# A fused attention and mixture-of-experts layer: ranked blocks of 512 tokens, scattered straight to the output

**Profile.** How to read it: one execution, slowest core, us unless ns; L and a number is a source line. 1 busy time by engine, 2 the same in 40 slices (tenths; PEclk the granted TensorE clock), 3 DMA queues, 4 the chain that set the end, 5 groups by cost and what they waited for, 6 DMA issues and landing times. The chain is left out here.

```text
span 2403.1 us, 61230 instructions; the slowest of 8 cores (2346.7 to 2403.1 us)
## 1 busy us (share of the span) xinstructions
PE 2077.0 (86%) x24392; PEld 1319.9 (55%) x24405; DVE 727.9 (30%) x1755; ACT 1423.9 (59%) x1655; POOL 290.0 (12%) x374
## 2 busy tenths in 40 slices
PE   5889989899989999999998967798889888896568
PEld 3566655565655556665655634555555555455443
DVE  5776354454452232232232221300000000001116
ACT  5678976677768788878877879612321233214520
POOL 0000000000001200000000010121111111113321
PEclk9999999999999999999999989899999999995559
DMA  9757799999858999999989588599999999971269
GB/s 263 243 184 189 115 178 210 209 192 215 177 113 195 224 145 179 177 150 168 164 141 167 117 211 106 90 216 174 269 274 228 234 258 272 266 153 56 77 181 333
DMA packets 103347, 451.31 MB, mean 188 GB/s; under 512 B 19792, under 2 KB 20384, under 8 KB 78624
## 3 DMA queue, kind: packets, MB, share of 16 engines
q0 software_dynamic: 50800, 239.34, 56.3%
q1 hardware_dynamic: 52272, 208.05, 28.7%
HBM read 645.23 MB, written 148.11 MB: 330 GB/s over the span
## 5 line engine op out<-in xcount | busy, mean ns | idle before, releaser
L697 ACT ACTIVATE apt<-pss 128x1024 bf16<-128x1024 f32 (+1 forms) x1120 | 1096.0, 1005 | 307.5 <-PE pss L572 250.7
L1209 ACT ACTIVATE mhs<-mph,mb 128x384 bf16<-128x384 f32 x416 | 233.3, 579 | 541.4 <-PE mph L1128 510.2
L1128 PE MATMUL mph<-mxt,pool 128*128 128x0 bf16 x3328 | 301.5, 234 | 76.5 <-ACT mhs L1209 41.0
L625 PE MATMUL psj<-pool 128*128 128x128 bf16 x4096 | 308.9, 222 | 12.4 <-DVE pool L779 5.6
L1128 PEld LDWEIGHTS mph<-mxt,pool 128*128 128x128 bf16 x3328 | 234.2, 100 | 143.2 <-issue 108.5
L617 PE MATMUL psj<-pool 128*128 128x512 bf16 x1024 | 302.5, 393 | 7.4 <-DMA pool<-xnt_sp 3.8
L625 PEld LDWEIGHTS psj<-pool 128*128 128x128 bf16 x4096 | 234.8, 99 | 107.9 <-issue 104.0
L572 PE MATMUL pss<-aqt,akt 64*128 64x512 bf16 (+3 forms) x1280 | 223.0, 362 | 45.0 <-ACT apt L697 32.5
L591 PEld LDWEIGHTS pso<-avp,apt 128*128 128x128 bf16 x4352 | 193.8, 99 | 118.4 <-issue 74.2
L591 PE MATMUL pso<-avp,apt 128*128 128x65 bf16 x4352 | 233.2, 196 | 28.4 <-DVE apt L802 10.6
L591 PEld LDWEIGHTS pso<-pool,apt 128*128 128x128 bf16 x4352 | 195.4, 97 | 88.7 <-issue 30.4
(11 more groups left out here) (149 smaller groups left out, 1433.7 us busy)
## 6 DMA issues: line engine op xcount, KB each, us to landing
pool<-xnt_sp SPq DMA_DIRECT2D x78, 1024.0 KB
w1qb<-w1q POOLq DMA_DIRECT2D x128, 512.0 KB
pool<-x_str SPq DMA_DIRECT2D x66, 512.0 KB, 9.5
ysort_sp<-pool SPq DMA_DIRECT2D x39, 512.0 KB
xnt_sp<-pool SPq DMA_DIRECT2D x16, 1024.0 KB, 7.7
w2qb<-w2q POOLq DMA_DIRECT2D x32, 512.0 KB
OT<-x_str SPq DMA_DIRECT2D x30, 512.0 KB, 6.3
xsort_sp<-OT SPq DMA_DIRECT2D x39, 256.0 KB, 12.1
```

The source lines that it names most:

```text
L625: ins = t.matmul(ps[:, a * 128:(a + 1) * 128], xt[:, cd, a * 128:(a + 1) * 128], wv[:, cd, 256:384], start=(cd == 0), stop=(cd == 7))
L697: s.activation(PT[u % NPT][:].rearrange("p (h q) -> p h q", h=2)[:, :, 0:n], ps_s[u % 2][:].rearrange("p (h q) -> p h q", h=2)[:, :, 0:n], ...
L1128: ins = t.matmul(ps_h[nh % 2][:, 0:CB].shape_from_register(tok), w1s[q][:, dc * 1024 + ffc * 128:dc * 1024 + ffc * 128 + 128], xsT[:, dc * ...
L1209: s.activation(hsl[:, ffc * CB:(ffc + 1) * CB], ps_h[nh % 2][:, 0:CB], AF.Silu, bias=b1blk[b % 2][:, ffc:ffc + 1]).then_inc(s_silu, 1)
```

**Timings so far.**

| what | value |
|---|---|
| median of 3 runs | 2418.73 us (2414.48 to 2492.78) |
| profiled execution | 2404.68 us, span of its slowest core 2403.1 us |
| spans of the eight cores | 2346.7 to 2403.1 us, granted clock 0.934 to 0.948 |
| TensorE busy | 2077.0 us (86%) |
| ScalarE busy | 1423.9 us (59%) |
| VectorE busy | 727.9 us (30%) |

**Task.**

```python
xn = layernorm(x)                                   # x: (2, 8192, 1024)
# 16 heads of 64, causal inside blocks of seq_len 8192
attn = softmax(mask(q @ k.T / sqrt(1024))) @ v @ w_o
# mixture of experts on the same xn
r = xn * rsqrt(mean(xn * xn) + 1e-6) * rms_w
scores = softmax(r @ gate_w.T)                      # 8 experts
e, s = argmax(scores), max(scores)
ye = silu(r @ W1[e] + b1[e]) @ W2[e] + b2[e]        # 1024 -> 4096 -> 1024, of the top expert only
out = x + attn + ye * s
```

**Modification.**

- Blocks hold 512 slots, so 11 suffice, and they are ranked by their number of tokens. The rank bounds the size: room for 512, 512, 512, 512, 409, 341, 292, 256, 192, 128 and 64 tokens, in 4, 4, 4, 4, 4, 3, 3, 2, 2, 1 and 1 groups of 128. SiLU covers a block's room. In the last three, 2, 4 or 8 of the 32 W1 groups share a PSUM bank, and W2's pieces come in between W1's.
- A table of each slot's token is made on the chip by one run of matmuls. Rows are gathered by it straight from the unsorted copy, and each block's result is added to gathered rows of x plus attention and scattered to the output. The sorted copy, its zero fill and the last phase's gather are gone.
- W_o of 12 chunks is done inside the eighth pair, and of 4 at the start of the block phase, with x added and the sum stored in DRAM.
- From the second pair on, attention's units go two by two: scores of two, then values of two.
- W2 is cut by output half and quarter of its rows. It always comes as f32: its bf16 copy is gone. Block 0's W2 isn't loaded ahead of the block phase.
- The routing's VectorE steps are spread over 28 slots three apart, the loads of the first pair's weights don't wait, and statistics for group 1 are made at once.

```diff
@@ -19,11 +19,16 @@
 TOWN, NCH = 2048, 16
 NG = 16
 NPAIR = 8
-CB = 384
+CB = 512
 NSUB = CB // 128
 NB = (TOWN + 8 * (CB - 1)) // CB
-NXS = NB * NSUB
+CAPS = [min(CB, TOWN // (r + 1)) if r < 8 else (TOWN - CB * (r - 7)) // 8 for r in range(NB)]
+SUBS = [-(-c // 128) for c in CAPS]
+KOF = [sum(SUBS[:r]) for r in range(NB + 1)]
+NXS = KOF[NB]
+HPB = [1 if r < 8 else CB // CAPS[r] for r in range(NB)]
 NJ = -(-TOWN // CB)
+W2_ORDER = [(0, 1, 2, 3) if r < 8 else (0, 2, 1, 3) for r in range(NB)]
...
+            pairs.append(range(a, a + k))
+            a += k
+        for k, us in enumerate(pairs):
+            self.slots[u0 + us[0]].score = us
+            self.slots[u0 + (us[0] + LAG if us[0] < per else pairs[k + 1][-1] if k + 1 < len(pairs) else n + 1)].value = us
         tend = [u0 + u for u in range(n) if U[u].last]
 
...
-        for c_ in range(NXS):
-            self.slots[u0 + per + 4 + 5 * c_].items.append(("zero", c_))
...
+        o7 = u0 + per * (NPAIR - 1)
+        e7 = [s + LAG + 4 for s in tend[4 * (NPAIR - 1):]]
+        half = [[("O", dn, tc, a) for dn in range(2) for a in range(4)] for tc in range(NW7)]
+        spread(e7[0], e7[2], [it for h_ in half[:8] for it in h_])
+        spread(e7[2], o7 + per, [it for h_ in half[8:] for it in h_])
...
                 w.wait_ge(s_pj, P.fin[P.use_last[NG * (NPAIR - 1) - 1]] + 1)
+                g_.dma_start(wob, w_o_in).then_inc(s_wol, 16)
+                for k in range(SUBS[0]):
+                    w.wait_ge(s_pjev, P.nth[("M", 0, 0)])
+                    w.wait_ge(s_hs[0], 16 * (NCH // 2))
+                    w.wait_ge(s_hs[1], 16 * (NCH // 2))
+                    w.wait_ge(s_xri, NXG)
+                    g_.indirect_dma_start(xsr[k], None, xs2_sp[:, :],
+                                          IndirectOffsetOnAxis(tok_of[:, k:k + 1], 0),
+                                          bounds_check=last_tok, oob_is_err=False).then_inc(s_xt[k], 16)
                 for i in range(4):
-                    w.wait_ge(s_xsc[i], 16 * (NCH // 4))
+                    w.wait_ge(s_cast[i], 16 * (NCAST // 4))
                 for q in range(4):
                     g_.indirect_dma_start(W1S[q], None, w1qb[:, :],
                                           IndirectOffsetOnAxis(wi32[:, q * NB:q * NB + 1], 0),
                                           bounds_check=last_row, oob_is_err=False).then_inc(s_gw1[q], 16)
-                last_half = g_.to_reg(NE * 1024 - 1)
-                for q in range(2):
-                    for h in range(2):
-                        g_.indirect_dma_start(W2S[q][:, h * 4096:(h + 1) * 4096], None, w2q[:, :],
-                                              IndirectOffsetOnAxis(wh32[h][:, q * NB:q * NB + 1], 0),
-                                              bounds_check=last_half, oob_is_err=False).then_inc(s_gw2[q][h], 16)
-                for k in range(NC2B - NC2L):
...
+                    elif kind == "O":
+                        w.wait_ge(s_wol, 16)
+                        w.wait_ge(s_pjev, P.nth[("T", NPAIR - 1, g // 4)])
+                        for cd in (2 * a, 2 * a + 1):
+                            ins = t.matmul(ps[:], OT[:, cd * TOWN + g * 128:cd * TOWN + (g + 1) * 128],
+                                           wob[:, cd * D + p * 512:cd * D + (p + 1) * 512],
...
                 for sl in P.slots:
-                    if sl.u is not None:
-                        scores(sl.u)
+                    for u in sl.score:
+                        scores(u)
                     for it in sl.items:
                         if it[0] in P.last_of:
                             piece(it)
-                    if sl.pv is not None:
-                        values(sl.pv)
+                    for u in sl.value:
...
+                    step(v.tensor_tensor(r3, n_b, n_a, ALU.is_equal))
+                    step(v.tensor_tensor(r3, r3, tri, ALU.mult))
+                    step(v.tensor_tensor(q3, n_b, n_a, ALU.is_gt))
+                    step(v.tensor_tensor(r3, r3, q3, ALU.add))
+                    step(v.reduce_sum(rank[:], r3, axis=AX.X))
+                    step(v.tensor_tensor(r3, blk_at.unsqueeze(2).broadcast_to([128, NB, NB]),
+                                         rank[:].unsqueeze(1).broadcast_to([128, NB, NB]), ALU.is_equal))
+                    yield
...
-        w2s = W2S + [Em(nc.sbuf_tensor(f"mw2{i}", [128, 8 * 1024], BF16))[:] for i in range(2, 4)]
+        w2s = [Em(nc.sbuf_tensor("mw20", [128, 8 * 1024], BF16))[:], W2S[1], OT[:, 8 * D:16 * D], W2S[0]]
         b1blk = [Em(nc.sbuf_tensor(f"mb1{i}", [128, 32], F32)) for i in range(2)]
...
+        FIN = [OT[:, i * 2 * D:(i + 1) * 2 * D].bitcast(F32) for i in range(NF)]
+        rest, part = FIN[0], FIN[1].bitcast(BF16)[:, 0:D]
         ps_h = [Em(nc.psum_tensor(f"mph{i}", [128, 512], F32)) for i in range(2)]
-        ps_y = [Em(nc.psum_tensor(f"mpy{i}", [128, 1024], F32)) for i in range(NSUB)]
-        PW = [[ps_y[i][:, dn * 512:(dn + 1) * 512] for dn in range(2)] for i in range(NSUB)]
-        PW.append([ps_h[0][:], ps_h[1][:]])
-        NPW = len(PW)
+        ps_y = [Em(nc.psum_tensor(f"mpy{i}", [128, 512], F32)) for i in range(NYB)]
+
...
             @blk.sync
             def _(sy):
...
+                def gather_x(b):
+                    for i in range(SUBS[b]):
+                        k = KOF[b] + i
+                        if k >= NXG:
+                            g_.wait_ge(s_xtp, k - NXG + 1)
+                        g_.indirect_dma_start(xsr[k % NXG], None, xs2_sp[:, :],
+                                              IndirectOffsetOnAxis(tok_of[:, k:k + 1], 0),
+                                              bounds_check=last_tok, oob_is_err=False).then_inc(s_xt[k % NXG], 16)
+
+                def gather_attn(b):
+                    if b == 0:
+                        g_.wait_ge(s_b2, B2_STEPS)
+                        for i in range(NXO):
+                            g_.wait_ge(s_axs[i], 16 * (NCH // NXO))
+                    for i in range(SUBS[b]):
+                        k = KOF[b] + i
+                        if k >= NF:
+                            g_.wait_ge(s_os[k % NF], 16 * (k // NF))
+                        g_.indirect_dma_start(FIN[k % NF], None, attnx_sp[:, :],
+                                              IndirectOffsetOnAxis(tok_of[:, k:k + 1], 0),
+                                              bounds_check=last_tok, oob_is_err=False).then_inc(s_ag[k % NF], 16)
+
+                def scatter_out(b):
+                    for i in range(SUBS[b]):
+                        k = KOF[b] + i
+                        g_.wait_ge(s_fin, y_of(b, 1, i) + 1)
+                        g_.indirect_dma_start(out_t[:, :], IndirectOffsetOnAxis(tok_of[:, k:k + 1], 0),
+                                              FIN[k % NF], None, bounds_check=last_tok,
+                                              oob_is_err=False).then_inc(s_os[k % NF], 16)
...
-                g_.dma_start(wob, w_o_in).then_inc(s_wol, 16)
-                g_.wait_ge(s_w2d, 8 * NB)
...
-                for tc in range(NCH):
-                    if tc >= NYG:
-                        g_.wait_ge(s_yx, tc - NYG + 1)
...
+                def w2_phase(b, piece):
                     wide = sh[b % 2][1:]
-                    if q == 0:
...
-                            t.wait_ge(s_yev, NSUB * b)
...
+                            t.wait_ge(s_fin, y_of(b, dn, SUBS[b] - 1) - NYB + 1)
                         t.wait_ge(s_b2, B2_STEPS)
                         t.wait_ge(s_eo, b + 1)
-                        for i in range(NSUB):
-                            for dn in range(2):
-                                t.matmul(ps_y[i][:, dn * 512:(dn + 1) * 512].shape_from_register(wide[i]),
-                                         eoh[b % 2][:], b2s[:, dn * 512:(dn + 1) * 512].shape_from_register(wide[i]),
-                                         start=True, stop=False)
-                    for ffc in range(8):
...
-                        for i in range(NSUB):
-                            for dn in range(2):
-                                w = ffc * 1024 + dn * 512
...
+                for b in range(NB):
+                    if b >= 8:
+                        w1_phase(b, (0, 1))
+                        w2_phase(b, 0)
+                        w1_phase(b, (2,))
+                        w2_phase(b, 2)
+                        w1_phase(b, (3,))
+                        w2_phase(b, 1)
+                        if b + 1 < NB:
+                            for i in range(SUBS[b + 1]):
+                                turn_x(b + 1, i)
+                            extents(b + 1)
+                        w2_phase(b, 3)
+                        continue
+                    w1_phase(b, range(4))
+                    w2_phase(b, 0)
+                    for i in range(min(2, SUBS[b + 1])):
+                        turn_x(b + 1, i)
+                    w2_phase(b, 1)
+                    for i in range(2, SUBS[b + 1]):
```

(164 more changed lines are left out.)

455 lines of the change are left out of this document (222 added, 233 removed).

**Outcome.** The changed kernel takes 2299.74 us as the median of four runs (2257.71 to 2459.92), and before takes 2416.61 us beside it. The profiled execution took 2257.71 us, its cores 2203.5 to 2255.9 us, with a granted clock of 0.947 to 0.960. Core 3, shown before with 2403.1 us, now has 2250.5 us.

What follows compares the result with a forecast made beforehand. TensorE was to bound attention (ScalarE its eighth pair), DMA the blocks with tokens, descriptors and small matmuls the remaining empty ones. 2419 - 112 - 72 + 18 + 14 + 35 - 35 = 2267, less 12: 2255 us, range 2195 to 2320.

Steps and rivals of the forecast that it cites:

- empty blocks: Behind the blocks with tokens: two of five go, three left take 17 us each, 51 for 163, a gain of 112.
- last phase: End of the kernel, 84 us: only a finish and a scatter, about 12 us, stay, a gain of 72.
- W_o of 12 chunks in the eighth pair: Attention's eighth pair: about 45 us of matmuls into some 25 us of room, about 18 lost.
- W_o of 4 chunks ahead of block 0: Start of the block phase: four chunks of W_o ahead of block 0 cost 14 us.
- W2 all in f32, and block 0's not loaded ahead: Blocks with tokens: f32 first quarter costs 6 us more per block from the third, block 0 lacks W2; 35 lost.
- attention's units in pairs: Attention: pairing halves TensorE's switches between scores and values, 0.03 to 0.05 us a unit for 840 units, about 35 gained.
- earlier start, shorter waits within a block: Kernel start and waits inside blocks: together some 12 us more gained.
- The feared starving of ScalarE: Attention, slow case: two score buffers starve ScalarE in pairs of units, 0.15 us on 980 units, 147 us; slower 0.01.

**Why the total came out right and four of its terms did not.**

The forecast was 2255 us; the changed kernel took 2258 us in its profiled execution, and the median of all runs, 2300 us, lay within the range. The total was right, but by terms that cancelled, which is luck where their sizes are concerned. What each term was to gain (with a minus, to lose), and what was measured, in us:

| term | forecast | measured |
|---|---|---|
| empty blocks | 112 | about 75 |
| last phase | 72 | about 74 |
| W_o of 12 chunks in the eighth pair | -18 | -14 |
| W_o of 4 chunks ahead of block 0 | -14 | -14 |
| W2 all in f32, and block 0's not loaded ahead | -35 | 19 |
| attention's units in pairs | 35 | 0 |
| earlier start, shorter waits within a block | 12 | not separated |
| sum | 164 | 140, of 155 |

**The main cause.** The kernel got faster mostly because less stands behind the last block with tokens. On core 3 that was 246 us before (163 of empty blocks, 83 of last phase) and is 96 us now; on the mean of the cores it fell by 151 us, and the whole by 148. Runs bear out the first part: with all empty blocks left out, the kernel before took 144 us less (in an execution whose attention happened to be 17 us longer, so about 161) and the changed one 87 us less, so the change took some 75 us of them. The last phase went whole, as its sums are now made block by block and W_o earlier. Second comes the bf16 copy of W2's first quarter, whose removal alone took the kernel before to 0.984, 38 us, by way of attention.

**Empty blocks: forecast 17 us for each of the three that stay, and a gain of 112 us; the term most mis-sized.** The 17 us were put together from SiLU, small matmuls and descriptors. Three cost 87 us, 29 each, and the gain is about 75. Part of what was left out shows between cores: on cores 4 to 7 the three took 55 us from the first to the last SiLU, on cores 0 to 3 81 to 83 us, with the same instructions. On core 3 ScalarE stood still there for 26 us in four stretches of up to 12 us with no releaser on its own core; on core 4 there is no such stretch. So fewer columns and fewer exchanges did buy something: from one empty block's first SiLU to the next it is 27 to 28 us on core 4 before, and 24 and then 20 after. But the time of the kernel is that of its slowest core. The rest of an empty block is a chain across TensorE and ScalarE, with TensorE at half clock (0.52) and busy for 54 of 96 us, ScalarE for 27, and a DMA share of 0.06.

**Last phase: forecast 72 gained.** It went from 83 us to none. The last block's own finish and scatter stay: they are in what is left of the 96 us when the 87 of the empty blocks are taken away, about 9 us, so about 74 were gained. Right.

**W_o: forecast 18 lost in the eighth pair and 14 ahead of block 0.** With all of it moved out of the pair, attention ended 14 us earlier on the mean of the cores (25 on core 3), and the matmuls of the 4 chunks took 14 us. Doing 12 chunks in the pair is worth 24 us against doing all at the start of the blocks. Right in kind and near in size.

**W2 in f32 and block 0 without its W2: forecast 35 lost for both; the sign of the first was wrong.** The forecast counted 6 us more in each block from the third, for six blocks with tokens, which is already 36, so its sum had no room for block 0. Blocks did take 80 to 85 us instead of 74 to 78 on core 3, from the fourth on, when the copy alone was removed. What was left out is what the copy cost while it was made. DMA was full with it, and attention's last exponential came 31 us sooner on the mean of the cores without it (47 on core 3); the second and third block took 61 and 62 us on core 3 instead of 80 and 76. The net was 38 us gained. In attention DMA had a share of 0.99, and it was read as harmless since TensorE was busy for 381 of 400 us. But TensorE wasn't at its pace there: from 1000 to 1200 us core 3 ran 2501 matmuls with the casts and 2640 without.

Loading W2's first half in the block phase then cost 21 us on the mean (25.6 on core 3). With both edits on the kernel before, the blocks with tokens took 630 us on the mean instead of 609, in the changed kernel 650, at a DMA share of 0.97 on core 3. So half of the 41 us comes from these two; the rest wasn't separated; candidates are the larger blocks and the traffic of rows, which the forecast took to be about equal. Against before, both together are a gain of 19 us (0.992) and not a loss of 35.

**Pairing: forecast 35 gained; measured nothing.** With units one by one the changed kernel took 0.9346 of before, with pairs 0.9358, well within the intervals. The forecast took TensorE's switches between a unit's scores and its values for lost time; with half as many the pace was the same. The feared starving of ScalarE, put at 147 us, did not come either: with pairs attention ended 2 us later on the mean of the cores.

**What stays open.** Without W_o and without the casts of W2, attention ends another 33 us earlier on the mean of the cores than with the copy alone removed (1452 against 1485 us). Candidates are the zero fill and the scatter of x, gone from attention, W1's casts in pieces of twice the length, the routing's steps spread out and the earlier first loads. They were not separated. In every profiled execution with empty blocks the cores of one die were 33 to 48 us longer than those of the other, without empty blocks 13 us before and 5 after. ScalarE's stops without a releaser (core 3 of the changed kernel: 76.4 us in the block phase, none on core 4) are found on the longer die; what makes them isn't known.

**What to carry to other kernels.**

Copying weights to a cheaper type while "nobody needs DMA" has a price of its own: put what each copy takes of all DMA engines beside what it saves, and look at the DMA share of the stage that hosts it. Price a block without work by what one takes on the slowest core (here 29 us) rather than by adding up its instructions (here 17), and take blocks out. Where DMA is full from the first block, a load moved behind the start costs nearly its full length, even if a later block pays. And look at all cores before one core of two executions is compared: here that difference was 47 us on one core and 31 on the mean.

**What the runs showed of the hardware.**

- Packets take longer when the DMA engines are full. With eight more casts in 330 us the software queue's share rose by 73 us of all 16 engines, while the hardware queue, whose work was the same, took 20% more time for each MB on the mean of the cores (28% on core 3). So a difference of shares is no more than an upper bound for what the casts themselves need (9 us each, where an estimate with the others' slowing taken off gives 4 or 5).
- TensorE stopped in the middle of eight matmuls without waits, for 2.72 us, while the DMA engines were full. Such gaps without a releaser added up to 39 us in the two largest lines of attention before, 15 us with the casts of W2 gone, and 7 us in the two largest of the changed kernel (core 3). They come at the same few places in every 256 instructions of TensorE: all 127 of over 1 us, on six cores of the kernel before. The Trainium skill, "Runtime: NRT & Kernel Launch", section "Instruction fetch mechanics", says that an engine's instructions come in blocks of 16 KiB, 256 instructions, by a DMA queue of its own, and calls the cost of crossing to the next block mostly hidden. The trace agrees with the first (the page of the profile counts an instruction queue with 203 packets and 3.33 MB before, and the gaps keep to a period of 256). It doesn't agree with the second where DMA is full, if these gaps are such fetches held up by other packets. That they are is inferred from their places and from their going with the casts, and no run held up the fetches alone.
- The cores of one die can need half as much time again for the same empty blocks: 81 to 83 us on four cores and 55 on the four others, from the first to the last SiLU of the changed kernel's three. Which die it is changed between executions.
- A skipped group of 128 tokens in W2 is nearly free: 64 matmuls of a quarter with three full groups of four took 10.77 us on core 3 of the changed kernel, and 48 with three of three 10.36 us before.
